# Expert tiles of 256 tokens with h computed transposed, and a reordered scatter stage

### What does this kernel compute?

```python
xn = layernorm(x)
s = attention(xn)           # 16 heads of 16, rotary, relative bias, causal; then Wo
# a mixture of 8 experts, 2 for each token
probs = softmax(h @ router.T); top_v, top_i = top_k(probs, 2); top_v /= top_v.sum()
for gu, dp, w in experts:   # gu 512 x 256, dp 256 x 256
    gate, up = split(h @ gu.T, 2)
    acc += w[:, None] * (silu(gate) * up @ dp.T)
out = x + s * silu(acc)
```

### What was edited?

An expert tile has R = 256 rows. Gate and up weights are no longer loaded once by phase_a: each tile loads its expert's (3 buffers), and they are the stationary operand, with 256 tokens moving, so that h comes out transposed. h is not transposed any more. A tile is worked in two halves: of h's columns for gate and up, of its tokens for the down product. There are 71 tiles, the last 18 interleaved with attention steps.

In phase_a the first block of 1024 tokens is split into two of 512, x is loaded ahead of the constants, the load of a later block is issued ahead of the stores of this one, loops are unrolled, and the zeros behind the queues are written by SyncE in eight plain DMAs of 256 rows.

```diff
+R = 2 * P
-NX = 2 * B * S // P + E
+QCAP = B * S + R
+NX = (2 * B * S + E * (R - 1)) // R
...
+        BLOCKS = [(0, 0, T // 2), (0, T // 2, T // 2)] + [(b, 0, T) for b in range(1, B)]
...
+            load(0)
             for dst, name in (...):
                 sp.dma_start(dst[:], cst[name]).then_inc(cst_loaded, 16)
-            load(0, 0)
-            load(1, 1)
+            load(1)
...
             def for_later(blk):
-                sp.dma_start(ffn["wgu"][:, bass.ds(blk, 1)], cst["wgu"][:, bass.ds(blk, 1)]).then_inc(ffn["loaded"], 16)
...
-                    store(blk, j)
-                    sp.wait_ge(xn_ready, blk * T + T)
-                    load(blk + 2, j)
-                    for_later(blk)
+            for k in range(NBLK):
+                if k + 2 < NBLK:
+                    sp.wait_ge(xn_ready, TILE0[k + 1])
+                    load(k + 2)
+                store(k)
+                if k >= 1:
+                    for_later(k - 1)
+            sp.wait_ge(pad_ready, 1)
+            for e in range(E):
+                row = nc.sync.value_load(padi[0:1, e:e + 1], min_val=0, max_val=DUMMY - R)
+                sp.dma_start(xs[bass.ds(row, R), :].rearrange("(c p) d -> p c d", p=P),
+                             zero[:].unsqueeze(1).to_broadcast([P, R // P, D])).then_inc(pad_done, 16)
...
-            for e in range(E):
-                nc.gpsimd.indirect_dma_start(
-                    xs[:, :], bass.IndirectOffsetOnAxis(ap=padi[:, e:e + 1], axis=0),
-                    zero[:], None, bounds_check=NROW - 1, oob_is_err=False).then_inc(pad_done, 16)
...
-        U = 4
+        U = 3
...
+            def load_weights(t):
+                if t >= U:
+                    sp.wait_ge(fgu_psum, 2 * (t - U) + 2)
+                e = nc.sync.value_load(tab[0:1, 1, t:t + 1], min_val=0, max_val=E - 1)
+                sp.dma_start(wgu[:, t % U], cst["wgu"][:, bass.ds(e, 1)].rearrange("p o k n -> p (o k) n")
+                             ).then_inc(wgu_loaded[t % U], 16)
...
+            for t in range(U):
+                load_tile(t)
+                load_weights(t)
...
+            for t in range(U, NX):
+                load_tile(t)
+                if t > U:
+                    load_weights(t - 1)
+                if t >= U + 2:
+                    store_tile(t - U - 2)
...
+            load_weights(NX - 1)
...
+            def gate_up(t, f):
+                pe.wait_ge(fxT_ready, t + 1)
+                if t >= 1:
+                    pe.wait_ge(fh_ready, 2 * t + f - 1)
+                if f == 0:
+                    pe.wait_ge(wgu_loaded[t % U], (t // U) * 16 + 16)
+                for c in range(2):
+                    for k in range(KD):
+                        at = c * F + f * P
+                        ins = M.matmul(gu_ps[:, f, c * R:(c + 1) * R], wgu[:, t % U, k, at:at + P],
+                                       fxT[:, t % 2, k, :], start=(k == 0), stop=(k == KD - 1))
+                ins.then_inc(fgu_psum, 1)
-            def transpose_h(t, j):
...
+            def half(t, f):
+                if f == 0:
+                    if t == TB:
+                        pe.wait_ge(att["loaded"], 16 * (4 + 2 * H))
+                    if t < NX - 1:
+                        transpose_x(t + 1)
+                    now[0], now[1] = now[1], expert(t)
+                gate_up(t, f)
+                if t >= 1:
+                    down(t - 1, f, now[0])
```

More of the change, by code:

```diff
@@ L156, in phase_a, with past_tiles @@
         CST = 16 * 7
[L158 to L166, removed]
+        BLOCKS = [(0, 0, T // 2), (0, T // 2, T // 2)] + [(b, 0, T) for b in range(1, B)]
+        NBLK = len(BLOCKS)
+        TILE0 = [sum(nt for _, _, nt in BLOCKS[:k]) for k in range(NBLK)]
+        def past_tiles(k):
+            return sum(nt for _, _, nt in BLOCKS[k % 2:k:2])
         block = ctx.enter_context(nc.Block())
@@ L171, in _, with load, store @@
         def _(sp):
-            for dst, name in ((wr, "wr"), (ident, "ident"), (lowerf, "lower"),
+            def load(k):
+                b, t0, nt = BLOCKS[k]
+                rows = slice(b * S + t0 * P, b * S + (t0 + nt) * P)
+                sp.dma_start(xb[:, k % 2, 0:nt], x[rows, :].rearrange("(t p) d -> p t d", p=P)
+                             ).then_inc(x_loaded[k % 2], 16)
+            def store(k):
+                b, t0, nt = BLOCKS[k]
+                j = k % 2
+                sp.wait_ge(xT_ready, (TILE0[k] + nt) // 2)
+                sp.dma_start(xT_dram[b, :, :, t0 * P:(t0 + nt) * P], xT[:, j, :, 0:nt * P]).then_inc(xT_stored[j], 16)
+                sp.wait_ge(slot_ready, k + 1)
+                sp.dma_start(slots_dram[b].rearrange("p (c t) -> p c t", c=2)[:, :, t0:t0 + nt],
+                             slot[:, j].rearrange("p (c t) -> p c t", c=2)[:, :, 0:nt]).then_inc(slot_stored[j], 16)
+                sp.dma_start(dl_dram[b, :, t0:t0 + nt], dl[:, j, 0:nt]).then_inc(slot_stored[j], 16)
+            load(0)
+            for dst, name in ((ident, "ident"), (wr, "wr"), (lowerf, "lower"),
                               (rev, "rev"), (eoff, "eoff"), (fone, "fone")):
@@ L237, in scatter @@
                 pool.sem_inc(ppassed, 1)
                 for c in range(2):
-                    for t in range(T):
+                    for t in range(nt):
                         nc.gpsimd.indirect_dma_start(
[L241 to L246, removed]
@@ L254, in _, with root @@
             for j in range(2):
-                pool.wait_ge(scattered[j], 16 * NT)
-            pool.wait_ge(pad_done, 16 * E)
+                pool.wait_ge(scattered[j], 32 * sum(nt for _, _, nt in BLOCKS[j::2]))
         @block.scalar
         def _(act):
-            def root(blk):
-                act.wait_ge(var_ready, blk + 1)
-                nc.scalar.activation(sd[:], var[:], ACT.Sqrt).then_inc(sd_ready, 1)
+            def root(k):
+                act.wait_ge(var_ready, k + 1)
+                nt = BLOCKS[k][2]
+                nc.scalar.activation(sd[:, 0:nt], var[:, 0:nt], ACT.Sqrt).then_inc(sd_ready, 1)
@@ L264, in _ @@
             root(0)
[L266 to L272, removed]
+            for k, (_, _, nt) in enumerate(BLOCKS):
+                if k >= 2:
+                    act.wait_ge(xT_stored[k % 2], (k // 2) * 16)
+                for c in range(nt // 2):
+                    act.wait_ge(xnT_psum, TILE0[k] // 2 + c + 1)
+                    nc.scalar.copy(xT[:, k % 2, :, c * 256:(c + 1) * 256],
@@ L273, in block_ @@
                                    ps[:, c % 2, :].rearrange("p (k s) -> p k s", k=KD)
                                    ).then_inc(xT_ready, 1)
-                    if c == 2 and not last:
-                        root(blk + 1)
-            pairs(act, block_)
+                    if c == nt // 2 - 2 and k + 1 < NBLK:
+                        root(k + 1)
         @block.vector
@@ L301, in norms @@
[L301 to L305, removed]
+            def norms(k):
+                j, nt = k % 2, BLOCKS[k][2]
+                v.wait_ge(x_loaded[j], (k // 2) * 16 + 16)
+                for t in range(nt):
                     V.bn_stats(stats[:, t, :], xb[:, j, t, :]).then_inc(dve, 1)
                     n[0] += 1
-                v.wait_ge(dve, base[0] + n[0])
+                v.wait_ge(dve, n[0])
@@ new lines, in norms @@
+                V.tensor_scalar(var[:, 0:nt], mv[:, j, 0:nt, 1], EPS, None, ALU.add).then_inc(var_ready, 1)
+                v.wait_ge(var_ready, k + 1)
+                v.wait_ge(sd_ready, k + 1)
+                seq(V.reciprocal(r0[:], sd[:]) if nt == T else V.reciprocal(r0[:, 0:nt], sd[:, 0:nt]))
+                seq(V.tensor_tensor(r1[:, 0:nt], r0[:, 0:nt], r0[:, 0:nt], ALU.mult))
+                seq(V.tensor_tensor(r2[:, 0:nt], r1[:, 0:nt], var[:, 0:nt], ALU.mult))
+                seq(V.tensor_scalar(r3[:, 0:nt], r2[:, 0:nt], -0.5, 1.5, ALU.mult, ALU.add))
@@ L331, in block_ @@
+                seq(V.tensor_tensor(rstd[:, j, 0:nt], r0[:, 0:nt], r3[:, 0:nt], ALU.mult))
+            norms(0)
+            for k, (_, _, nt) in enumerate(BLOCKS):
+                j = k % 2
+                if k >= 2:
+                    v.wait_ge(scattered[j], 32 * past_tiles(k))
+                    v.wait_ge(xnT_psum, TILE0[k - 1] // 2)
+                for t in range(nt):
                     V.tensor_scalar(xn[:, j, t, :], xb[:, j, t, :], mv[:, j, t, 0:1], rstd[:, j, t:t + 1],
                                     ALU.subtract, ALU.mult).then_inc(xn_ready, 1)
-                if not last:
-                    norms(i, j + 1)
@@ L341, in block_ @@
+                if k + 1 < NBLK:
+                    norms(k + 1)
+                v.wait_ge(lg_psum, k + 1)
+                seq(V.tensor_copy(lg[:, 0:nt], ps[:, 2, 0:nt * E].rearrange("p (t e) -> p t e", t=nt)))
+                V.tensor_copy(lg2[:, 0:nt], lg[:, 0:nt]).then_inc(lg_read, 1)
+                v.wait_ge(lg_read, k + 1)
                 for c, src in ((0, lg), (1, lg2)):
                     if c == 1:
```

(226 more changed lines are left out.)

220 lines of the change are left out of this document (72 added, 148 removed).

### What did one profiled run look like?

One profiled execution on the slowest core, in us unless ns is written; L12 is line 12 of the kernel. 1 busy time (PEld: TensorE's weight loads), 2 busy tenths in 40 slices (PEclk: granted clock), 3 DMA queues, 4 the chain that ended last, 5 costly groups with the idle time before them and its releaser, 6 DMA issues.

```text
span 2014.7 us, 34416 instructions
## 1 busy us (share of the span) xinstructions
PE 1716.4 (85%) x10133; PEld 922.3 (46%) x10133; DVE 1487.5 (74%) x4709; ACT 1056.5 (52%) x2307; POOL 892.9 (44%) x886
## 2 busy tenths in 40 slices
PE   4342499999999998998999889989988998998888
PEld 3342266666666444444444444434444443443266
DVE  5556133333346799999989998899999899999756
ACT  1010133333342466776676676667667666766642
POOL 2776500000121266566556655665665556565200
PEclk9555699999999999999899999999999999999999
DMA  5776333332244343453454345344434534453389
GB/s 182 254 276 216 121 108 108 108 107 87 79 100 95 73 82 67 71 97 54 75 92 67 61 91 82 54 90 74 71 55 95 81 57 91 69 75 64 102 263 352
DMA packets 191739, 218.91 MB, mean 109 GB/s; under 512 B 60567, under 2 KB 154010, under 8 KB 189516
## 3 DMA queue, kind: packets, MB, share of 16 engines
q1 hardware_dynamic: 178892, 182.68, 40.7%
q0 software_dynamic: 12672, 34.10, 5.1%
HBM read 95.70 MB, written 76.69 MB: 86 GB/s over the span
## 4 chain that ended last, share of the span: by engine, by line
PE 57%; DVE 17%; ACT 8%; issue 3%; DMA 1%; SPq 1%; ACTq 0%; DVEq 0%
PE c_ps L1041 11%; PE c_ps L993 10%; PE c_ps L941 8%; PE c_ps L959 8%; PE c_ps L980 8%; ACT at_prob L1322 6%; DVE c_ps L1210 6%; DVE c_ps L1180 5%; PE c_ps L1059 5%; DVE c_mp L1185 3%; PE c_ps L1109 2%; DVE c_mp L1180 2%; ACT c_part L1310 2%; PE c_ps L949 1%; PE c_ps L1033 1%
## 5 line engine op out<-in xcount | busy, mean ns | idle before, releaser
L1322 ACT ACTIVATE at_prob<-c_ps 128x512 f32<-128x512 f32 (+2 forms) x1248 | 647.3, 568 | 244.1 <-DVE c_ps L1210 201.6
L1210 DVE TENSOR_TENSOR c_ps<-c_ps,att_bias 128x240 f32<-128x240 f32 (+2 forms) x896 | 381.2, 439 | 83.7 <-PE c_ps L980 76.1
L1180 DVE CUSTOM_DVE_ANT_1 c_ps<-c_ps,att_biasT 128x512 f32<-128x512 f32 x600 | 408.1, 707 | 26.0 <-PE c_ps L959 23.3
L993 PE MATMUL c_ps<-at_prob,c_vst 128*32 128x512 f32 (+3 forms) x3072 | 328.6, 500 | 46.7 <-ACT at_prob L1322 46.6
L980 PE MATMUL c_ps<-at_qst,at_kst 99*128 99x512 bf16 (+3 forms) x1152 | 318.8, 334 | 23.1 <-ACT at_prob L1322 19.0
L959 PE MATMUL c_ps<-at_kst,at_qst 96*128 96x512 bf16 (+3 forms) x1152 | 298.8, 332 | 20.7 <-ACT at_prob L1322 16.0
L1041 PE MATMUL c_ps<-ffn_wgu,ffn_xT 128*128 x544 | 260.2, 601 | 2.4 <-ACT ffn_xT L1363 1.8
L1429 POOL TENSOR_TENSOR c_ra<-c_qkf,att_cos 128x512 f32<-128x512 f32 x64 | 81.4, 1272 | 398.5 <-ACT c_qkf L1296 398.4
L1236 DVE SCALAR_TENSOR_TENSOR ffn_th<-ffn_th,c_ps 128x256 f32<-128x256 f32 x136 | 57.3, 421 | 255.2 <-ACT ffn_th L1369 255.2
L980 PEld LDWEIGHTS c_ps<-at_qst,at_kst 99*128 99x128 bf16 x1152 | 99.7, 98 | 270.9 <-issue 97.7
L1185 DVE TENSOR_REDUCE c_mp<-c_ps 128x1 f32<-128x384 f32 (+3 forms) x352 | 217.4, 633 | 0.0
(11 more groups left out here) (146 smaller groups left out, 2401.1 us busy)
## 6 DMA issues: line engine op xcount, KB each, us to landing
at_qst<-c_part SPq DMA_DIRECT2D x144, 128.0 KB, 4.4
at_kst<-c_part SPq DMA_DIRECT2D x144, 128.0 KB, 5.8
ffn_x<-queue_x SPq DMA_DIRECT2D x136, 128.0 KB, 2.0
tiles_y<-ffn_y SPq DMA_DIRECT2D x136, 128.0 KB, 1.7
at_xb<-in_x SPq DMA_DIRECT2D x8, 1024.0 KB, 6.0
xT<-a_xT SPq DMA_DIRECT2D x8, 1024.0 KB, 11.8
att_xT<-xT SPq DMA_DIRECT2D x8, 1024.0 KB, 5.7
gate<-at_z SPq DMA_DIRECT2D x32, 256.0 KB, 2.4
```

The costliest lines, as they stand in the source:

```text
L993: ins = M.matmul(o_ps[32 * h:32 * h + 32, c0:c1], vst[:, g, kt, h, :], prob[:, (kt * G + h) % PS, c0 - kt * P:c1 - kt * P], start=(kt == 0 ...
L1180: ins = V.tensor_tensor_reduce(out=scores, in0=scores, in1=table, scale=1.0, scalar=LOWEST, op0=ALU.add, op1=ALU.max, accum_out=out[:, h, ...
L1210: V.tensor_tensor(near, near, bias[:, j * G + h:j * G + h + per, 0:w], ALU.add).then_inc(biased, 1)
L1322: nc.scalar.activation(prob[:, at:at + per, c:e], bank(u, "piece", q)[:, 0:per * (e - c)].rearrange("p (h k) -> p h k", h=per), ACT.Exp).t ...
```

### How fast was the old version?

| | us |
|---|---|
| median of 3 runs | 2022.38 |
| lowest, highest | 2015.89, 2022.74 |
| the profiled execution, device time | 2016.5 |
| its span in the trace | 2014.7 |
| TensorE busy | 1716.4 |
| VectorE busy | 1487.5 |
| ScalarE busy | 1056.5 |
| GpSimd busy | 892.9 |

### Did it help?

The kernel needs nearly the same time, 0.46% less.

The changed kernel takes 2011.24 us (median of 5, 2006.25 to 2014.12), the kernel before, run beside it, 2021.64 (median of 5). The ratio is 0.9954, 95% interval 0.9934 to 0.9974: 10 us faster, where 24 were forecast.

| stretch, us | before | after | difference |
|---|---|---|---|
| start to the expert stage | 223.70 | 215.73 | -7.97 |
| from there to the first projection of the attention | 314.77 | 313.83 | -0.94 |
| from there to the first attention piece | 142.55 | 141.62 | -0.93 |
| the rest, whose code is unchanged | 1333.7 | 1335.3 | +1.6 |

A forecast was written before the change was run, and what follows sets the result against it. The prediction took GpSimd's issue of indirect DMAs to bound the scatter stage and TensorE the expert stage. Gains of 19 + 5 = 24 us off 2022 gave 1999 us, range 1987 to 2012.

The forecast's parts named there:

- 24 were forecast: Whole kernel: total gain in us, 19 from the scatter stage plus 5 net from the expert stage, off 2022.
- 19 forecast: Scatter stage: gain in us, with its end near 197 to 203 us where the expert stage started at 223.7.
- the forecast's 1999: Whole kernel: forecast time in us, given as 24 off 2022, range 1987 to 2012.
- The paddings come off GpSimd, 10.3 us: Scatter stage: eight padding scatters leave GpSimd, saving 8 x 1.29 = 10.3 us.
- Loading x ahead of the stores should close most of the roughly 13 us in which GpSimd waits for slots: Scatter stage: issuing the next block's x load ahead of the stores closes most of roughly 13 us of gaps.
- 143 had been forecast: Scatter stage: after the first 16 scatters, the remaining 112 at 1.275 us each take 143 us.
- The 13 us themselves: Scatter stage: roughly 13 us in all of GpSimd gaps, 1 to 4 us each, where a block's slots come late.
- The early start brings little; 16 scatters by 54 us: Scatter stage: scattering starts at about 25 us, but VectorE's chain opens gaps; 16 scatters done by 54 us, 55 before.
- A tile of 256 tokens costs 5.62 us, and weights loaded for each tile don't slow it: Expert stage: 5.62 us instead of 6.06 without h's transposes, 399 against 412 us; late weights, about 2049 us, held unlikely.
- 4 us given back at the start of the tiles: Expert stage: the first weight loads cost 4 us of the 13 us gained.
- 4 us given back to SyncE's order at the end: Last 18 tiles: SyncE's order costs 4 us, the last tile's weights being issued behind the load of the maxima.
- instead of 5: Expert stage: net gain of 5 us, from 13 less 4 for first weight loads and 4 for SyncE's order.

### Why was the prediction wrong?

Main cause: nearly all of the measured gain, 10 us, is the writing of zeros taken off GpSimd. That part alone, put into the kernel before, measured 2010.7 us; the whole change measured 2011.2. That they agree so closely is in part chance: with the zeros alone the expert stage started at 211.6 us in the profile, with the whole change at 215.7, and the whole change made up for it later. Of the forecast's 24 us, 14 did not come, most of them in the scatter stage (8.0 us measured, 19 forecast), because a buffer that was free too late and logits at half clock kept GpSimd waiting as before. (2022 less 24 is 1998; the forecast's 1999 is a slip.)

- *The paddings come off GpSimd, 10.3 us.* Right. SyncE issues the eight plain DMAs in 11.08 us from 193.56 on, while GpSimd is still scattering; with this part alone the expert stage started 12.1 us earlier. The Trainium skill (DMA: Bandwidth & Descriptors, section "SWDGE vs HWDGE vs iDMA") puts it as "transpose or plain → SP/ACT (HWDGE)", and irregular transfers on GpSimd. The trace agrees: the paddings need only a start row each, and SyncE's queue took all eight.
- *Loading x ahead of the stores should close most of the roughly 13 us in which GpSimd waits for slots.* This is the step that failed. The wait for x did go, but where the logits ran at half clock it was not the one that ended last. A block's slots need a free buffer, and that is free only when the scatters of the block two before have landed, 5.6 us after the last was issued; then 19.0 us go into normalization, transposes, logits and the choice of experts. Together that is 24.6 us, longer than the 20.4 us in which GpSimd scatters the block between. The forecast did not add this loop up, and the profile of the kernel before had it: there the chain took 18.0 to 19.5 us in five blocks, with the wait for x in it, and in a block in which VectorE waited 1.13 us for x it then waited 2.48 us more for the logits, which took 6.83 us. In the changed kernel the blocks with logits at 6.83 us took 18.8 to 19.0 us, those at 3.7 to 4.1 us took 15.9 to 16.1. The gaps merged, from one at nearly every block to a longer one at every second block, and the pace stayed: 154.2 us from the 17th to the last scatter, 153.1 before. With a third buffer the gaps vanish, the same stretch takes 141.7 us (143 had been forecast), the expert stage starts 11.4 us earlier and the kernel takes 1999.6 us.
- *The 13 us themselves* were read too high. They are the idle times before GpSimd's late scatters with the 0.30 us that stands before every scatter; without it they are 11.2. Of these, 4.1 us come after the first scatter of the last block, where no slots are waited for, so that late slots cost 7.2 us. In the changed kernel late slots cost 10.6 us and the gap in the last block 1.9. What causes that one stays open; it is gone with the third buffer.
- *The early start brings little; 16 scatters by 54 us.* Right in its reason, a little short in size: the 17th scatter starts at 57.3 us, against 55.6 before. With the first block not halved the stage ends at 216.0 us instead of 215.7.
- *A tile of 256 tokens costs 5.62 us, and weights loaded for each tile don't slow it.* Right to the digit: 5.62 us, TensorE busy for 280.00 of 280 us, 202 GB/s instead of 100.
- *4 us given back at the start of the tiles.* Right: the stretch up to the first projection of the attention holds 53.5 tiles at 5.62 us, 300.7 of its 313.8 us, so 13.1 us of start; before it held 101 tiles of 128 at 3.02, 305 of 314.8, so about 9.6 us.
- *4 us given back to SyncE's order at the end.* Right in the mechanism, but the 4 us were half of what it cost: the last tile's weights sit behind the load of the attention's maxima, TensorE idles for 6.28 us and then runs at half clock, 2.7 us more. With these weights issued first the tail, from the first projection to the first attention piece, is 8.4 us shorter (133.3 us; in four profiles with the old order it is 139.8 to 142.7). So the expert stage gained 1.9 us instead of 5.

With the third buffer and the last tile's weights issued first the kernel takes 1990.8 us, 20 us less than the changed kernel: the buffer's release in the scatter stage and the order of one DMA in the tail cost more than the 14 us that were missing. Executions of the changed kernel differ by up to 20 us. Two of its profiles, 7.4 us apart, differ by 2.0 us in the scatter stage and by 4.7 us behind the first attention piece; what sends an execution one way or the other was not settled.

### What carries over to other kernels?

When a producer writes into two buffers that an asynchronous transfer empties, add up the whole loop, from the last issue over the landing and every engine of the chain to the next issue, and compare it with the time to empty one buffer; taking away a wait that is not the last of that loop moves the gaps and does not close them. An engine that is always issuing is relieved by moving work to another queue, and that can be all that a large change gives. In a queue that runs in program order, look at what the last item stands behind.

### What was not expected of the hardware?

- The same 32 logit matmuls took 6.83 us or about 3.9 us from block to block. In the changed kernel those that followed 12.75 us of idle time took 6.83 us, at a granted clock of 0.50 (1.2 GHz); those that followed 2.67 us took 3.94, at 0.92 on average from 105.4 to 109.3 us, so mostly at 2.4 GHz. That fell out badly: the late blocks had the slow ones. The idle time alone does not decide it: with three buffers 7.07 us followed 2.83 us of idle time, and with the last tile's weights issued first 4.32 us followed 9.79.
- An idle label of "issue" on GpSimd hid a semaphore wait of 3.7 us in the changed kernel that a third buffer took away.
- With the third buffer, scatters of 128 rows kept 1.277 us from start to start on average over 111 intervals in a row, beside all the stage's other transfers.
